# A graph layer on one core: the setup ahead of its main loop in another order

**Profiler page.** How to read it: one execution, slowest core, us unless ns; L and a number is a source line. 1 busy time by engine, 2 the same in 40 slices (tenths; PEclk the granted TensorE clock), 3 DMA queues, 4 the chain that set the end, 5 groups by cost and what they waited for, 6 DMA issues and landing times.

```text
span 1774.4 us, 32810 instructions
## 1 busy us (share of the span) xinstructions
PE 1694.1 (95%) x8524; PEld 1397.9 (79%) x8524; DVE 1662.4 (94%) x4729; ACT 1292.4 (73%) x2195; POOL 1079.5 (61%) x1209
## 2 busy tenths in 40 slices
PE   3799999999999999999999999999999999999994
PEld 2688888788887888878887888878888888878873
DVE  3789999999999999999999999999999999999995
ACT  2487787777787777778777777777777777777763
POOL 0576776576675777667676767666767666422233
PEclk9799999999999999999999999999999999999998
DMA  4388888888888878877888877888888888877752
GB/s 147 79 266 250 246 253 248 241 236 263 243 247 246 247 234 264 246 243 244 256 240 254 243 243 242 258 239 241 253 248 239 247 255 238 258 237 246 252 196 96
DMA packets 151084, 418.00 MB, mean 236 GB/s; under 512 B 48227, under 2 KB 48852, under 8 KB 150894
## 3 DMA queue, kind: packets, MB, share of 16 engines
q1 hardware_dynamic: 102126, 312.24, 56.2%
q0 software_dynamic: 48768, 103.63, 21.6%
HBM read 186.59 MB, written 233.42 MB: 237 GB/s over the span
## 4 chain that ended last, share of the span: by engine, by line
PE 81%; DVE 10%; issue 4%; ACT 2%; DMA 1%; SPq 0%; DVEq 0%; POOLq 0%; ACTq 0%
PE pT L1202 9%; PE pL L1146 9%; PE pL L1147 9%; PE pL L1150 9%; PE pR L1146 8%; PE pR L1147 8%; PE pR L1150 8%; PE pA L1146 5%; PE pA L1147 5%; PE pA L1150 5%; PE pA L1230 5%; DVE z_T_lo L667 2%; DVE y_rows L652 1%; DVE xst_bn L663 1%; DMA dst_rows<-in_L_gnn_W_r 1%
## 5 line engine op out<-in xcount | busy, mean ns | idle before, releaser
L465 POOL DMA_INDIRECT dense_edges<-rec_stage x504 | 606.4, 1203 | 209.0 <-issue 116.8
L989 ACT ACTIVATE z_rows<-x_rows,xst_rs_nm 128x511 f32<-128x511 f32 x392 | 296.5, 804 | 168.6 <-DVE xst_rs_nm L634 168.6
L1146 PE MATMUL pL<-ws_hi,z_T_hi 128*128 128x512 f32 x784 | 318.3, 406 | 0.0
L1146 PE MATMUL pR<-ws_hi,z_T_hi 128*128 128x512 f32 x784 | 318.0, 406 | 0.0
L1147 PE MATMUL pL<-ws_lo,z_T_hi 128*128 128x512 f32 x784 | 309.6, 395 | 0.0
L1147 PE MATMUL pR<-ws_lo,z_T_hi 128*128 128x512 f32 x784 | 309.2, 394 | 0.0
L989 ACT ACTIVATE out_rows<-y_rows,yst_rs_nm 128x512 f32<-128x512 f32 x392 | 296.5, 806 | 0.0
L658 DVE BATCH_NORM_STATS2 yst_bn<-y_rows 128x6 f32<-128x512 f32 x392 | 270.4, 690 | 6.8
L663 DVE BATCH_NORM_STATS2 xst_bn<-x_rows 128x6 f32<-128x512 f32 x392 | 264.1, 674 | 0.2 <-issue 0.2
L667 DVE TENSOR_TENSOR z_T_lo<-pT,z_T_hi 128x1024 fp32r<-128x1024 f32 x196 | 237.3, 1211 | 6.1 <-ACT z_T_hi L1005 6.1
L477 POOL DMA_INDIRECT dst_rows<-in_x,edge_idx x102 | 102.3, 1003 | 202.5 <-DVE ya_rows L788 182.5
(11 more groups left out here) (140 smaller groups left out, 3162.5 us busy)
## 6 DMA issues: line engine op xcount, KB each, us to landing
pass_b_sums<-sums SPq DMA_DIRECT2D x196, 514.0 KB
x_rows<-in_x SPq DMA_DIRECT2D x196, 512.0 KB
result<-out_rows SPq DMA_DIRECT2D x196, 512.0 KB
dense_edges<-rec_stage POOLq DMA_INDIRECT x504
edge_idx<-dense_edges SPq DMA_DIRECT2D x102, 1.5 KB
src_rows<-in_x,edge_idx POOLq DMA_INDIRECT x102, 6.0
dst_rows<-in_x,edge_idx POOLq DMA_INDIRECT x102, 4.1
dst_sums<-pass_b_sums,edge_idx POOLq DMA_INDIRECT x102, 5.0
```

Of the source, the lines that this page charges most:

```text
L465: pool.indirect_dma_start(out=dense[:, :], out_offset=bass.IndirectOffsetOnAxis(ap=STG[:, u, j, 3:4], axis=0), in_=STG[:, u, j, 0:3], in_o ...
L989: return a.activation(to, rows, ACT.Identity, bias=st[4][:, slot, t:t + 1], scale=st[3][:, slot, t:t + 1])
L1146: m_.matmul(bank, chunk(hi, k), w_hi[:, k, :], start=start and k == 0, stop=False)
```

**Old kernel.**

| What | Before |
|---|---|
| Median of 3 runs | 1778.35 us (1778.22 to 1779.41) |
| Profiled execution, its own time | 1776.16 us |
| Span of its profile | 1774.4 us |
| Granted TensorE clock, mean | 0.988 of full |
| PE busy | 1694.1 us, 95% |
| DVE busy | 1662.4 us, 94% |
| ACT busy | 1292.4 us, 73% |
| POOL busy | 1079.5 us, 61% |
| DMA | 418.00 MB, mean 236 GB/s |
| Chain that ended last | PE 81%, DVE 10%, issue 4%, ACT 2% |

**Task.**

```python
h = _layer_norm(node_feature, gamma, beta)
summed = segment_sum(h[src], dst, num_segments=n)
cnt = segment_sum(ones, dst, num_segments=n)
mean = summed / maximum(cnt, 1.0)[:, None]
out = mean @ W_l.T + b_l + h @ W_r.T
out = relu(out) + node_feature
x = _layernorm(x + out, axis=-1)
```

**Modification.** Loads: the four shifted views of `dst` come from one buffer `e_x` (three transfers) beside the `src` one, four in place of eight. The two weight matrices are asked for in halves, after the edges have landed, and the three small vectors by ACT's queue. Record fields: ACT casts the lists, and PE makes each field as a sum of products with scaled identities, in place of DVE arithmetic and transposes; DVE copies the four fields out ahead of the branch. The branch comes before the weight work. The weights are added on DVE and the sum transposed once. Folding is spread over round -1; the first product takes its 128-row chunks in the order 1, 2, 3, 0 with chunk 0 made last; the left weights are transposed and split one chunk a round in rounds 0 to 3. `FAR` is 2^16 in place of 2^20.

```diff
+K_ORDER = (1, 2, 3, 0)
-            sp.dma_start(e_d[:, :], dst.rearrange("(p c) -> p c", c=C)).then_inc(s_edges, 16)
+            sp.wait_ge(s_pad, 1)
+            sp.dma_start(e_x[1:P - 1, :],
+                         bass.AP(dst.tensor, C - 1, [[C, P - 2], [1, C + RUN + 2]])).then_inc(s_edges, 16)
...
-            sp.dma_start(G[:, :, :],
-                         w_l.rearrange("(k p) i -> p k i", p=LANES)).then_inc(s_w, 16)
...
+            sp.wait_ge(s_edges, 16 * 4)
+            for h in range(2):
+                for buf, weights in ((G, w_l), (XA, w_r)):
+                    sp.dma_start(buf[:, PAIR * h:PAIR * (h + 1), :],
+                                 weights[h * GROUP:(h + 1) * GROUP, :].rearrange("(k p) i -> p k i", p=LANES)
+                                 ).then_inc(s_w[h], 16)
...
# DVE, ahead of the branch
-            v.tensor_copy(f_b[:, :], e_s[:, :]).then_inc(s_field, 1)
-            v.tensor_copy(f_v[:, :], e_d[:, :]).then_inc(s_field, 1)
-            link(v.tensor_tensor(f_a[:, :], e_prev[:, :], e_d[:, :], ALU.is_equal))
-            v.scalar_tensor_tensor(out=f_a[:, :], in0=f_a[:, :], scalar=float(FAR), in1=e_d[:, :],
-                                   op0=ALU.mult, op1=ALU.add).then_inc(s_field, 1)
...
             dve.wait_ge(s_flagp, 1)
+            v.tensor_copy(flag[:, :], PL[0][0:1, 0:1]).then_inc(s_flag, 1)
+            for i in range(4):
+                records(i, i + 1)
...
# DVE, in the fast path
+            def weights_summed():
+                for h in range(2):
+                    dve.wait_ge(s_w[h], 32)
+                    v.tensor_tensor(T[:, h, :, 0:D], G[:, PAIR * h:PAIR * (h + 1), :],
+                                    XA[:, PAIR * h:PAIR * (h + 1), :], ALU.add).then_inc(s_wsum, 1)
...
+                if q == -1:
+                    step_b(first, None, None, None, weights_folded, None, bias_folded)
+                    step_b(second, None, None, first_low, None, None, None)
+                    return
...
# ACT
+            a.dma_start(gcol[:, :], gamma.rearrange("(k p) -> p k", p=LANES),
+                        allow_slow_non_contiguous=True).then_inc(s_small, 16)
+            a.dma_start(bcol[:, :], beta.rearrange("(k p) -> p k", p=LANES),
+                        allow_slow_non_contiguous=True).then_inc(s_small, 16)
+            a.dma_start(blrow[0:1, :], b_l.rearrange("(a d) -> a d", a=1)).then_inc(s_small, 16)
...
+            act.wait_ge(s_edges, 16 * 4)
+            a.activation(r_src[:, :], e_s[:, :], ACT.Identity).then_inc(s_field, 1)
+            a.activation(r_x[:, :], e_x[:, :], ACT.Identity).then_inc(s_field, 1)
...
# PE
-            pe.wait_ge(s_w, 32)
-            for k, bank in enumerate(W_BANKS[0]):
-                for o in range(KC):
-                    m_.matmul(chunk(bank, o), weight(G, o, k), ident[:, :], start=True, stop=False)
-                    last = m_.matmul(chunk(bank, o), weight(XA, o, k), ident[:, :], start=False, stop=True)
-                last.then_inc(s_wT, 1)
...
+            field_columns(0, [(r_src, same)])
+            field_columns(1, [(r_dst, same)])
...
+            field_columns(2, [(r_dst, same), (f_prev, id_far)])
...
+            field_columns(3, [(r_no, same), (r_dst, id_minus), (f_nl, id_minus_far)])
+
+            def weights_folded():
+                pe.wait_ge(s_wsum, 2)
+                pe.wait_ge(s_rec, 4)
+                for k, bank in enumerate(SUM_BANKS):
+                    for o in range(KC):
+                        last = m_.transpose(chunk(bank, o), chunk(T[:, o // PAIR, o % PAIR, :], k), ident[:, :])
+                    last.then_inc(s_wT, 1)
...
+                if s.at == 0:
+                    pe.wait_ge(s_wlo, KC - 1)
+                    tile(0, lambda: pe.wait_ge(s_wlo, KC))
+                    transposed_rows()
+                    tile(1)
+                    return
...
+                if 0 <= q < KC:
+                    weights_left(q)
```

More of the change, by code:

```diff
@@ L38 @@
 RUN = WINDOW - STRIDE + 1
-FAR = 1 << 20
+FAR = 1 << 16
 MARGIN = 200
@@ L93, in gnn_kernel @@
     STATW = D + 2
-    assert C <= D and C % P == 0 and NG % 2 == 0 and P * N % E == 0
+    assert C <= D and C % P == 0 and NG % 2 == 0 and P * N % E == 0 and ROWS <= FAR and N <= FAR
     def blocks_for(w):
@@ L187, in gnn_kernel @@
         earlier = sb("earlier", [LANES, LANES])
[L189 to L193, removed]
+        e_x = YA[0:P, 0, 0:C + RUN + 2].bitcast(i32)
+        e_prev, e_d, e_next, e_run = (e_x[:, k:k + C] for k in (0, 1, 2, RUN + 2))
+        e_s, e_no = YA[0:P, 1, 0:C].bitcast(i32), OA[0:P, 0, 0:C].bitcast(i32)
+        r_x, r_src, r_no = OA[0:P, 1, 0:C + RUN + 2], ZG[0:P, 0, 0:C], ZG[0:P, 1, 0:C]
+        r_dst = r_x[:, 1:C + 1]
+        f_a, f_b = (T[0:P, 2, i, 0:C] for i in range(PAIR))
+        f_v, f_nl, f_prev = (TA[0:P, i, 0:C] for i in range(3))
+        id_far, id_minus, id_minus_far = (O[0:P, 0, 0, i * LANES:i * LANES + P] for i in range(3))
+        assert C + RUN + 2 <= D
         late = sb("late", [P, QB], i32)
@@ L213, in gnn_kernel @@
         W_BANKS = (PS + PR, PL + PT[::-1])
-        s_w, s_edges, s_small = sem("weights_in"), sem("edges_in"), sem("small_in")
+        SUM_BANKS, FIELD_BANKS = PL + PR, PS + PT
+        s_w = [sem(f"weights_in{i}") for i in range(2)]
+        s_edges, s_small = sem("edges_in"), sem("small_in")
+        s_wsum, s_first, s_wlT, s_wlhi = (
+            sem(n) for n in ("weights_summed", "first_row", "weights_left_T", "weights_left_hi"))
         s_pad, s_id0, s_const = sem("edge_pads_set"), sem("ident_zeroed"), sem("constants_set")
@@ L621, in _, with folded_low @@
+            def weights_folded():
+                dve.wait_ge(s_half, 1)
+                dve.wait_ge(s_bias, 1)
+                for k in range(KC):
+                    dve.wait_ge(s_raw, k + 1)
+                    v.scalar_tensor_tensor(out=rows_of(O, k), in0=rows_of(Y, k), scalar=gcol[:, k:k + 1],
+                                           in1=PS[0][:, :], op0=ALU.mult, op1=ALU.subtract).then_inc(s_folded, 1)
+            def folded_low(n, k):
+                dve.wait_ge(s_whi, n)
                 v.tensor_tensor(ws_lo[:, k, :], rows_of(O, k), ws_hi[:, k, :].bitcast(f32),
@@ L622, in _, with bias_folded @@
                                 ALU.subtract).then_inc(s_wlo, 1)
-            for i in range(2, 4):
-                records(i, PS[i - 2], s_rec)
+            def bias_folded():
+                for k in range(1, KC):
+                    dve.wait_ge(s_folded, k + 1)
+                    folded_low(k, k)
+                dve.wait_ge(s_bias, 2)
+                v.tensor_scalar(rows_of(O, 0)[0:1, :], PS[1][0:1, :], 0.5, None, ALU.mult).then_inc(s_folded, 1)
+                dve.wait_ge(s_folded, KC + 1)
@@ L626, in reciprocal, with first_low, weights_left_low @@
+            def first_low():
+                folded_low(KC, 0)
+            def weights_left_low(k):
+                dve.wait_ge(s_wlhi, k + 1)
+                v.scalar_tensor_tensor(out=wl_lo[:, k, :], in0=PS[k % 2][:, :], scalar=gcol[:, k:k + 1],
+                                       in1=wl_hi[:, k, :].bitcast(f32), op0=ALU.mult,
+                                       op1=ALU.subtract).then_inc(s_wlo, 1)
             def reciprocal(st, s, sd_ready, done):
@@ new lines, in _ @@
+            a.dma_start(bcol[:, :], beta.rearrange("(k p) -> p k", p=LANES),
+                        allow_slow_non_contiguous=True).then_inc(s_small, 16)
+            a.dma_start(blrow[0:1, :], b_l.rearrange("(a d) -> a d", a=1)).then_inc(s_small, 16)
+            act.wait_ge(s_const, 1)
+            a.activation(w_first[0:1, 0:1], ident[0:1, 0:1], ACT.Sqrt)
+            for to, scale in ((id_far, FAR), (id_minus, -1), (id_minus_far, -FAR)):
+                a.activation(to, ident[0:P, 0:P], ACT.Identity, scale=float(scale)).then_inc(s_scaled, 1)
@@ new lines, in _, with raw_weights @@
+            a.activation(r_no[:, :], e_no[:, :], ACT.Identity).then_inc(s_scaled, 1)
+            act.wait_ge(s_edges, 16 * 4)
+            a.activation(r_src[:, :], e_s[:, :], ACT.Identity).then_inc(s_field, 1)
+            a.activation(r_x[:, :], e_x[:, :], ACT.Identity).then_inc(s_field, 1)
+            def raw_weights():
+                raw_copies(SUM_BANKS[0:1], Y, s_wT, 0, s_raw)
+                act.wait_ge(s_half, 1)
+                a.activation(w_first[0:1, :], SUM_BANKS[0][0:1, :], ACT.Identity,
+                             scale=gcol[0:1, 0:1]).then_inc(s_first, 1)
+                for k in range(1, KC):
+                    act.wait_ge(s_wT, k + 1)
+                    a.activation(Y[:, k // PAIR, k % PAIR, :], SUM_BANKS[k][:, :], ACT.Identity).then_inc(s_raw, 1)
@@ L982, in _, with folded_high, weights_left_high @@
+            def folded_high(k):
+                act.wait_ge(s_folded, k + 1 if k else KC + 1)
                 a.activation(ws_hi[:, k, :], O[:, k // PAIR, k % PAIR, :], ACT.Identity).then_inc(s_whi, 1)
+            def weights_left_high(k):
```

(133 more changed lines are left out.)

64 lines of the change are left out of this document (31 added, 33 removed).

**Effect.** Faster: a run takes 1.4% less time than it did.

The kernel after takes 1754.34 us (median of 4 runs, 1753.42 to 1756.05), the kernel before 1778.88 us (4 runs): a ratio of 0.9863, 95% interval 0.9852 to 0.9875, or 24.5 us less.

A forecast was written before the change was run, and what follows sets the result against it. PE was taken to bound the kernel from the first product on. A setup gain of 24 to 26 us, less about 2 and perhaps 1 us paid back, left about 23 us net: 1755 us, range 1749 to 1765.

The forecast's parts named there:

- Edges in at 9 to 11 us: Setup loads: edges landed at about 9 to 11 us, not 18.17, with half the transfers gone and no weights competing.
- Flag by 18: Setup, behind the edges: checks of some 7 us, then the flag by 18 us instead of 32.80.
- Records to about 22: Setup, behind the flag: four record copies of 0.9 us each, done at about 22 us.
- Small loads holding ACT for about 10 us: Setup on ACT: issuing the small loads (3.85 us and two like it) takes about 10 us before it can cast.
- Weights in at 20: Setup loads: weights, asked for at 10 us, are in at 20 us.
- Sums and 16 transposes to 27: Setup, behind the weights' arrival: two sums and 16 transposes, done at 27 us.
- First row, folding and bias to 33: Setup, behind the weight transposes: first row, folding and bias, done at 33 us.
- First product at 36 to 38: End of the setup: first product at 36 to 38 us rather than 62, a gain of 24 to 26 us.
- Paid back, 3 us: Given back: 16 left-weight transposes at 0.13 us, about 2 us, and perhaps 1 us of PE waiting for ACT and DVE.
- A low clock after the sparse setup: PE's clock may be low after the sparse setup, as it was before; no size given.
- The strongest way to the other side: Rounds 0 to 3: left weights' extra work and later weights outweigh the setup's saving, about 1783 us; slower given 0.03.

**Why the prediction was right.**

**What bounds the kernel.** The prediction held that PE is the bound from the first product on, so that a shorter setup comes through to the end. It did. The first product moved from 62.19 to 36.48 us, 25.7 us. The first rectification (DVE's addition of the input rows to a step's rectified product) moved by 22.6 us and the last of 196 by 21.9, and the median fell by 24.5 us, from 1778.88 to 1754.34. The forecast was 1755. The 2.6 us between 21.9 and 24.5 lie in no trace: the stretch behind the last step took 53.8 us in the profiled execution of before and 55.6 in that of after, which works the other way. That the median met the forecast within 1 us is in part luck.

**The main cause** is the rearranged computing in the setup, above all its order, and not the loads. With the new computing and the old loads the first product came at 44.17 us, 18.0 of the 25.7, and the median was 14.7 us below the kernel before. With the new loads and the old computing it came at 57.08 us, 5.1 earlier, and the median was 8.0 us below. The remaining 2.6 us come only with both. The first weight transpose on PE stayed at 23 us; what was cut is the chain behind it, 39.1 us to the first product before and 13.3 after. Its pieces, three tried alone and three read from traces only:

- Left weights out of the setup: put back ahead of the first product, they brought it 7.7 us later and the median 4.3 us higher.
- Row statistics, normalization and transposes of the first step under the weight work: with the folding put ahead of them the first product was 4.3 us later, the median 10.7 us higher, of which about 3 us lie behind the last step, where PE stood at the lower clock for longer.
- The fold no longer behind the bias row: with that wait put back the first rectification was 3.0 us later, the median 6.3 us higher, of which about 3 us again lie behind the last step.
- The first tile's product ahead of the next transposes, read only: with the folding put ahead of the rounds, the row chain from statistics to product took 6.5 us, in the kernel before 10.9.
- The flag and the branch ahead of the weight work, read only: before, 2.2 us passed on PE between the last weight product and the product that spreads the first row over the partitions (31.60 to 33.78 us), with transposes of the left weights and the flag's product between them. With the weights summed by PE in the new order the spreading follows the last product directly.
- Records copied ahead of the weights, read only: the copies left the stretch between the fold and the row statistics (twice 1.8 us), but they were moved and not taken off the chain. The weights were in by 17 us (the DMA moved nothing from 17 to 18 us), and the sums of the weights start at 20.74, when the copies end. No run shows that this gains anything.

These prices overlap and don't add up to 18.0, and making the record fields on ACT and PE, which is also a part of the 18.0, was not undone alone.

**The terms of the sum.**

- Edges in at 9 to 11 us: 9.45. Flag by 18: 17.00. Records to about 22: 20.7. As forecast.
- Small loads holding ACT for about 10 us: wrong in size. The three issues took 0.42, 0.52 and 0.67 us on ACT's queue, against 3.85, 3.83 and 2.63 on SP's behind the weights. It cost the forecast nothing, as ACT waited for the edges until 9.45 us in any case.
- Weights in at 20: in the kernel with the new loads alone PE had them at 17.08. The kernel after does not use that, since DVE copies records until 20.7.
- Sums and 16 transposes to 27: PE was done by 26.8. First row, folding and bias to 33: the fold ended at 31.7, but the bias row only at 36.2, longer at half clock (5.49 us of beta products against 3.59). This step was 3 us too early. It cost the forecast nothing, as the first product takes chunk 0, the only one that needs the bias row, last. First product at 36 to 38: 36.48.
- Paid back, 3 us, of which 2 for the left weights' transposes and 1 for waits: the trace has 3.8 at the last rectification. The left weights' part is as forecast: 0.60 us of transposes ahead of the first rectification and 1.4 us in rounds 0 to 3, where the lead over the kernel before falls from 22.6 to 21.2 us; with them put ahead of the first product it stays level there. PE's waits for low parts in the first step are 0.7 us (0.26 and 0.40). Not in the forecast is the rest of the first step's 3.1 us, the transposing of the next tiles between its two tiles (1.27 us) above all. From the eighth to the last rectification 0.7 us comes back.
- A low clock after the sparse setup: right. The granted clock averaged 0.56 from 23 to 34 us, that is, it stood mostly at the lower of its two levels, 1.2 of 2.4 GHz. It was back at 1.00 when the first product started, where before it was still low (0.77 us for the first product against 0.47). By the Trainium skill's page "TensorE: Matmul & The Clock Gate", Part 1, "the default state is throttled, and activity releases the throttle"; the trace agrees in that the clock fell while PE stood idle for 3.46 us (1.00 from 21 to 22 us, 0.56 from 23 to 34) and stayed at 1.00 where the weights were summed by PE without a gap.

The strongest way to the other side, that the left weights in rounds 0 to 3 and later weights delay the steps by more than the setup saves, did not come about: rounds 0 to 3 gave back 1.4 us, and all steps after the first together 0.7.

**What to carry to other kernels.**

Ahead of a loop that is bound by one engine, what is cut from the serial setup comes through nearly whole (25.7 us at the first product, 21.9 at the last step), and its largest part may be order: ask of each piece whether the first step needs it, and put what it doesn't need into rounds with slack or under a wait. Loads and order are to be weighed together: the same loads were worth 5.1 us at the first product in the old order and 7.7 in the new. Less work on the engine can be worth nothing if it makes that engine wait: halving PE's transposes through a sum on DVE brought the first product 2.1 us later, through the wait and the clock, and left the median where it was. And a piece that is moved is not yet off the chain: the record copies held the sums of the weights by 3.7 us in their new place.

**What the runs showed of the hardware that was not expected.**

- The same two weight matrices (2.1 MB) were asked for from 4.84 us and in at 23.05 beside eight edge transfers and ahead of the small vectors on one queue; asked for from 9.41 us with nothing else under way they were in by 17.08. In the second case the DMA moved about 400 GB/s, in the first some 250, and from 16 to 22 us only about 100. The small vectors' 4-byte pieces (1058 packets, when alone on ACT's queue) are the likely cause of that slow stretch; it wasn't tried alone. The Trainium skill's page "DMA: Bandwidth & Descriptors", section "Issuing engines are not separate DMA queues", says that transfers started by different engines run on the same 16 DMA engines, and that starting them from several saves only the issuing time, which is usually small beside the transfer. Here that time was not small: the issuing of `gamma`, 2 KB, took 3.85 us behind the weights on SP and 0.42 us on ACT with nothing ahead of it.
- From the last rectification to the end took 53.8 us (before), 55.6 (after), 54.2 (weights summed by PE) and 58.6 (both kernels with the fold moved), with the same program there. Windows of 5 us show PE at the lower clock for a part of it, each time another (0.51 from 1725.6 us on in the kernel before, 0.50 from 1713.7 on in the kernel after, 0.50 from 1744.6 on with the fold ahead of the rounds): this stretch of dependent window work is exposed to the clock, which the bulk of the kernel, at 1.00 from 300 us on, is not.
- The profile gives a granted clock of 1.00 from 0 to 34 us in the kernel before, while the first weight transposes at 23.05 us took 0.63 us for each product of two records and began 0.42 us apart, against 0.39 and 0.22 us from 26 us on. At the start of an execution the durations tell the level better than that column.
